# Preparing the first cross-attention batch inside the last self-attention batch, and moving small DVE work

**Profile.** The page is one execution under the profiler, slowest core; times in us unless marked ns, Lnnn a source line. Parts: engine busy times, 40 slices in busy tenths (PEclk is TensorE's granted clock), DMA queues, the critical chain, the costliest instruction groups (busy, mean ns, idle before and its releaser), DMA issues.

```text
span 1838.7 us, 23434 instructions
## 1 busy us (share of the span) xinstructions
PE 1558.2 (85%) x6688; PEld 675.0 (37%) x6688; DVE 1069.2 (58%) x2107; ACT 882.3 (48%) x1157; POOL 463.4 (25%) x755
## 2 busy tenths in 40 slices
PE   3379898989999989558888988888899788899999
PEld 1122233233323223222333433333343355566766
DVE  3057777787777777437777777777778110112120
ACT  1157777677777877213545455554555300122221
POOL 2431606052341500173243342514411000000000
PEclk9689999999999999766989889999999989999999
DMA  3233122140303130033332323333231256400000
GB/s 144 63 66 75 53 52 77 29 99 25 77 28 75 37 66 1 34 108 108 102 97 79 90 75 96 94 98 97 52 96 30 59 130 155 115 12 23 17 17 23
DMA packets 99817, 127.51 MB, mean 69 GB/s; under 512 B 9328, under 2 KB 85808, under 8 KB 98448
## 3 DMA queue, kind: packets, MB, share of 16 engines
q1 hardware_dynamic: 95248, 117.26, 23.4%
q10 hardware_dynamic: 4480, 9.18, 2.0%
HBM read 91.41 MB, written 35.00 MB: 69 GB/s over the span
## 4 chain that ended last, share of the span: by engine, by line
PE 65%; DVE 12%; issue 7%; ACT 5%; DMA 4%; POOL 4%; SPq 2%; ACTq 0%; DVEq 0%; POOLq 0%
PE psum L566 10%; PE psum L670 6%; PE psum L837 6%; PE psum L828 6%; PE psum L696 6%; PE psum L682 5%; DVE SS L1326 4%; PE psum L660 3%; PE psum L537 3%; PE psum L549 3%; PE psum L647 2%; PE psum L556 2%; PE psum L579 2%; PE psum L778 2%; DVE mx L1425 2%
## 5 line engine op out<-in xcount | busy, mean ns | idle before, releaser
L1326 DVE SCALAR_TENSOR_TENSOR SS<-psum,cs,G 128x512 f32<-128x512 f32 x512 | 357.2, 744 | 160.6 <-ACT G L878 157.8
L1425 DVE TENSOR_REDUCE mx<-psum 128x1 f32<-128x512 f32 x512 | 334.7, 688 | 117.2 <-PE psum L670 113.2
L958 ACT ACTIVATE PP<-psum 128x1024 f32<-128x1024 f32 x256 | 259.7, 1021 | 218.2 <-PE psum L682 201.5
L566 PE MATMUL psum<-PP,v 128*64 128x512 f32 x1024 | 281.6, 629 | 46.1 <-ACT acc L908 42.4
L884 ACT ACTIVATE PP<-SS 128x1024 f32<-128x1024 f32 x256 | 269.2, 1051 | 34.5 <-DVE SS L1326 34.5
L878 ACT ACTIVATE G<-psum,cs 128x512 f32<-128x512 f32 x256 | 175.8, 687 | 144.9 <-PE psum L556 140.8
L670 PE MATMUL psum<-heads 96*128 96x512 bf16 x512 | 195.3, 415 | 56.7 <-DVE mx L1425 53.6
L682 PE MATMUL psum<-heads 99*128 99x512 bf16 x508 | 162.2, 404 | 13.2 <-issue 11.4
L696 PE MATMUL psum<-PP,vx 128*32 128x512 f32 x1024 | 143.0, 632 | 5.2 <-ACT PP L958 5.2
L670 PEld LDWEIGHTS psum<-heads 96*128 96x128 bf16 x512 | 51.4, 101 | 243.4 <-DVE mx L1425 194.4
L1384 DVE TENSOR_TENSOR xs<-psum,xs 128x512 f32 (+1 forms) x16 | 11.1, 692 | 181.0 <-PE psum L837 181.0
(11 more groups left out here) (187 smaller groups left out, 1941.7 us busy)
## 6 DMA issues: line engine op xcount, KB each, us to landing
scr_xk<-part SPq DMA_DIRECT2D x96, 128.0 KB
heads<-scr_xk SPq DMA_DIRECT2D x32, 384.0 KB, 4.1
sq<-scr_n SPq DMA_DIRECT2D x32, 256.0 KB
heads<-scr_q SPq DMA_DIRECT2D x32, 256.0 KB, 5.8
heads<-scr_k SPq DMA_DIRECT2D x32, 256.0 KB, 6.6
v<-in_mask SPq DMA_DIRECT2D x8, 1024.0 KB, 4.9
scr_k<-part SPq DMA_DIRECT2D x48, 128.0 KB
scr_xq<-part SPq DMA_DIRECT2D x48, 128.0 KB
```

The costliest lines, as they stand in the source:

```text
L566: last = nc.tensor.matmul(ACC[64 * half:64 * half + 64], v1[:, par, kb, h], PP[:, kb // 2, 2 * (kb % 2) + half], start=(kb == 0), stop=(kb ...
L958: nc.scalar.activation(PP[:, kb % 2, 2 * p:2 * p + 2], psum[:, 2 * p:2 * p + 2], ACT.Exp, scale=float(XD) ** -0.5).then_inc(xexp_done, 1)
L1326: vec.scalar_tensor_tensor(SS[:, kb % 2, half], PAIR[kb % 2][half][:], cs[:, half, h:h + 1], G[:, kb % 2], ALU.mult, (ALU.add, ALU.subtrac ...
L1425: vec.tensor_reduce(mx[:, i % NB, 4 * g + i // NB:4 * g + i // NB + 1], MAXB[i % 2], AX.X, ALU.max, negate=True).then_inc(m_done, 1)
```

**Starting point.**

- median of 3 runs: 1836.08 us (1834.8 to 1837.88)
- the profiled execution's own time: 1840.55 us
- its span: 1838.7 us
- PE busy: 1558.2 us (85%)
- DVE busy: 1069.2 us (58%)
- ACT busy: 882.3 us (48%)
- POOL busy: 463.4 us (25%)
- chain that ended last: PE 65%, DVE 12%, issue 7%, ACT 5%, DMA 4%, POOL 4%

**Reference program.**

```python
# self: 8 heads, two score maps each
G = jnp.tanh(delta_gain * (L1 - L2))
A1 = softmax(L1 + G); A2 = softmax(L2 - G)
y = (A1 - lambda_full * A2) @ v          # then an RMS norm per head, @ Wo.T + bo
...
# cross: 16 heads of 16
scores = where(mask == 0, -1e9, Q @ K.T / sqrt(16))
x = softmax(scores) @ V                  # then @ w_o.T
...
x = x + attn(layernorm(x)); x = x + xattn(layernorm(x), ctx, mask); x = x + ffn(layernorm(x))
```

**Patch.**

- The last self batch has its own list of jobs (one psum bank, `SELF_LAST`), and the other job bank carries ten jobs of the cross attention in ten of its slots (`AHEAD_SLOTS`): keys, values, queries and the transposed rows of batch 0, and a key job of batch 1. DVE's statistics, normalisation and count of masked entries of batch 0 and Pool's splitting of queries and keys lie in that batch too, and so do the transfers, but for the keys, whose rows are still in use.
- What is left between the stages is the maxima of the first two groups, now through four psum banks, with the last head, the last output projection and the rows of batch 1 in between.
- In every cross batch Pool splits the maxima instead of DVE, and the mxT jobs stand half a slot later. DVE's sum of the mask, statistics and normalisation for the batch after next are cut in pieces over more slots.
- In every self batch, in the slots with `kb == 2`, the values (first block of a head) come after the job and the difference instead of before them.

```diff
+SELF_LAST = (
+    (2, "head", 7), (6, "head", 0), (10, "head", 1), (12, "yT", 0), (13, "yT", 1), (15, "head", 2), (18, "head", 3),
+    (20, "o", 0), (22, "o", 1), (24, "head", 4), (27, "head", 5), (30, "head", 6))
...
 CROSS_JOBS = (
-    (0, LATE, "mxT", 0), (1, LATE, "group", 3), (2, EARLY, "yT", 0), (2, LATE, "k", 1), (3, EARLY, "yT", 1),
-    (3, LATE, "q", 1), (4, LATE, "mxT", 1), (5, EARLY, "o", 0), (5, LATE, "group", 0), (6, LATE, "v", 0),
...
+    (0, LATE, "group", 3), (1, EARLY, "mxT", 0), (2, EARLY, "yT", 0), (2, LATE, "k", 1), (3, EARLY, "yT", 1),
+    (3, LATE, "q", 1), (4, EARLY, "o", 0), (4, LATE, "group", 0), (5, EARLY, "mxT", 1), (5, LATE, "o", 1),
...
+AHEAD_SLOTS = {1: 0, 3: 1, 5: 2, 7: 3, 11: 4, 17: 5, 19: 6, 21: 7, 23: 8, 28: 9}
...
             def self_sequence(b, par, jobs, before, more, others=None):
...
-                    if t >= LAG:
+                    if t >= LAG and kb != LAG:
                         self_values(T, b, par, t - LAG)
...
                     if t in jobs.slot:
                         job = jobs.slot[t]
                         self_job(job, jobs, *job_sequence(job, b, par))
+                    if others and t in others:
+                        cross_job(*CROSS_AHEAD[others[t]], others[t])
                     if t + 1 < TILES:
                         difference(T, par, t + 1)
...
+                    if kb == LAG:
+                        self_values(T, b, par, t - LAG)
...
+            def first_max_tile(s, i, masked):
+                k = 16 * s + i
+                if k >= 4:
+                    pe.wait_ge(m_done, FREE + k - 3)
+                o, head, t = bank[i % 4], 4 * s + i // NB, i % NB
...
-            pe.wait_ge(x_done, 1)
+            self_sequence(B - 1, 1, last, True, False, AHEAD_SLOTS)
...
# POOL, cross sequence
-                pool.wait_ge(xpv_done, at(b, 16, FREE))
-                place_values(3)
+                split_maxima(4 * b + 1, 1)
+                if not isinstance(b, int) or b:
+                    pool.wait_ge(xpv_done, at(b, 16, FREE))
+                    place_values(3)
...
                     cross_parts(1, b + 1, jobs.of["q", 1])
+                split_maxima(4 * b + 2, 2)
...
+                split_maxima(4 * b + 3, 3)
...
# DVE, cross sequence
-                    if kb == 0 and (one or g < 3):
-                        split_maxima(s + 1, (g + 1) % 4)
...
-                    if two and t == 4:
+                    if two and t == 3:
                         find_masked(b + 2)
+                    if two and t in (4, 5):
+                        sum_masked(b + 2, t - 4)
```

More of the change, by code:

```diff
@@ L67, with __init__ @@
 class Jobs:
-    def __init__(self, listed, used, keep=lambda kind, n: True):
+    def __init__(self, listed, used, keep=lambda kind, n: True, banks=2):
         self.slot, self.of, self.used = {}, {}, list(used)
@@ L74, in __init__ @@
             if keep(kind, n):
-                self.used[i % 2] = self.used[i % 2] + 1
-                self.of[kind, n] = self.slot[slot] = (kind, n, i % 2, self.used[i % 2])
+                k = i % banks
+                self.used[k] = self.used[k] + 1
+                self.of[kind, n] = self.slot[slot] = (kind, n, k, self.used[k])
     def each(self, kinds):
@@ L143, in schedule, with in_ahead @@
     sixth = Jobs(SELF_JOBS, middle(B - 3).used, lambda kind, n: kind not in AFTER_NEXT)
-    last = Jobs(SELF_JOBS, sixth.used, lambda kind, n: kind not in AFTER_NEXT and kind not in NEXT)
-    behind = Jobs(SELF_JOBS, last.used, lambda kind, n: (kind, n) in BEFORE)
+    last = Jobs(SELF_LAST, sixth.used, banks=1)
+    behind = Jobs(SELF_LAST, last.used, lambda kind, n: (kind, n) in BEFORE, banks=1)
     return ahead, second, first, middle, sixth, last, behind
+def in_ahead(kind, i, n):
+    return CROSS_AHEAD.index((kind, i, n))
 def at(turn, each, n):
@@ L240, in build @@
         vn = ysq
+        mf_half = acc[:, 2:4]
         zero = sb("zero", [P, 1])
@@ L451, in cross_transfers, with read_queries, read_keys @@
                             load_primitive(sp, i, i, two)
-            sp.wait_ge(layer_done, 1)
-            load_mask(0)
-            load_ctx(0)
+            def read_queries(g):
+                h = slice(4 * g, 4 * g + 4)
+                p0 = 0
+                for n in (3, 2, 1):
+                    sp.dma_start(qx[p0:p0 + n * XD, h], scr_xq[h, 0:n].rearrange("h j d s -> (j d) h s")
+                                 ).then_inc(xheads_ready, 16)
+                    p0 += n * XD
+            def read_keys(g):
+                h = slice(4 * g, 4 * g + 4)
+                sp.dma_start(kx[0:XK, h], scr_xk[h].rearrange("h j d s -> (j d) h s")).then_inc(xheads_ready, 16)
+            load_ctx(0)
+            sp.wait_ge(pv_done, NB + (B - 1) * TILES)
+            load_mask(0)
+            sp.wait_ge(xjob_read, in_ahead("v", 1, 0) + 2)
+            load_ctx(1)
+            sp.wait_ge(l_ps, 2 * (B - 1) * TILES)
+            write_parts(0, 0)
+            sp.wait_ge(xscr_written[0], 144)
+            read_queries(0)
+            read_queries(1)
+            write_parts(0, 1)
+            sp.wait_ge(xscr_written[1], 144)
+            read_queries(2)
+            sp.wait_ge(xheads_ready, 3 * 48)
+            sp.wait_ge(l_ps, 2 * B * TILES)
+            read_keys(0)
+            sp.dma_start(kx[XK:XK + 3], scr_one).then_inc(ones_loaded, 16)
             sp.wait_ge(mask_read, 1)
             load_mask(1)
[L458 to L467, removed]
+            sp.wait_ge(xheads_ready, 3 * 48 + 16)
+            read_keys(1)
+            sp.wait_ge(xheads_ready, 3 * 48 + 32)
+            read_keys(2)
+            shift_rows(0, 0, in_ahead("mxT", -1, 0))
             cross_transfers(0, cross_first(), True, True)
@@ L569, in self_values, with self_sequence @@
                 last.then_inc(pv_done, 1)
-            def self_sequence(b, par, jobs, before, more):
+            def self_sequence(b, par, jobs, before, more, others=None):
                 T = b * TILES
@@ L580, in self_sequence @@
                                          heads[r, 2 * par, h, :], start=True, stop=True).then_inc(l_ps, 1)
-                    if t >= LAG:
+                    if t >= LAG and kb != LAG:
                         self_values(T, b, par, t - LAG)
-                    elif before:
+                    elif t < LAG and before:
                         self_values(T - TILES, b - 1, 1 - par, TILES + t - LAG)
@@ L619, in _ @@
             self_sequence(B - 2, 0, sixth, True, True)
[L620 to L624, removed]
             def cross_job(kind, i, n, count):
@@ L739, in cross_sequence, with behind_job, ahead_job @@
                     units(True)
+            def first_max_tile(s, i, masked):
[3 more added lines that the diff above has]
+                o, head, t = bank[i % 4], 4 * s + i // NB, i % NB
+                last = nc.tensor.matmul(o, qx[0:XK, head, t * P:(t + 1) * P], kx[0:XK, head, :], start=True,
+                                        stop=not masked)
+                if masked:
+                    last = nc.tensor.matmul(o, identb[:], mnext[:, t], start=False, stop=True)
+                last.then_inc(m_ps, 1)
+            def behind_job(kind, i):
+                self_job(behind.of[kind, i], behind, B - 1, 1)
+            def ahead_job(kind, i, n):
+                cross_job(kind, i, n, in_ahead(kind, i, n))
             def cross_start(masked):
+                pe.wait_ge(s_done, 2 * FREE + 2 * B * TILES)
                 if masked:
                     pe.wait_ge(mnext_ready, 1)
[L744 to L748, removed]
+                pe.wait_ge(xheads_ready, 3 * 48 + 16)
+                for i in range(16):
+                    first_max_tile(0, i, masked)
+                    if i == 3:
+                        behind_job("head", 7)
+                ahead_job("mxT", -1, 0)
+                pe.wait_ge(xheads_ready, 3 * 48 + 32)
+                for i in range(16):
+                    first_max_tile(1, i, masked)
+                    if i == 5:
+                        behind_job("yT", 0)
+                        behind_job("yT", 1)
+                    elif i == 8:
+                        behind_job("o", 0)
+                    elif i == 11:
+                        behind_job("o", 1)
+                ahead_job("xT", 0, 1)
+                ahead_job("xT", 1, 1)
+                ahead_job("q", 0, 1)
+                ahead_job("count", 0, 0)
+                pe.wait_ge(m_done, FREE + 32)
+                pe.wait_ge(ones_loaded, 16)
                 pe.wait_ge(shift_ready, 16)
@@ L769, in _ @@
                 cross_start(True)
+            pe.wait_ge(job_read[0], 1 + behind.used[0])
+            pe.wait_ge(xjob_read, len(CROSS_AHEAD) + 1)
             cross_sequence(0, cross_first(), True)
@@ L927, in self_sequence @@
                         evacuate_job(job, job_sequence(job, b, par)[1])
+                    if others and t in others:
+                        kind, i, n = CROSS_AHEAD[others[t]]
```

(126 more changed lines are left out.)

95 lines of the change are left out of this document (50 added, 45 removed).

**Forecast.** Between the stages only a chain was taken to bound the kernel; in self batches other than the last, PE. Sum: 1836 - 55 (gap) + 9 (last self batch) - 7 (values' order) - 17 (cross batches) = 1766 us, range 1738 to 1796.

**Effect.** Faster: a run takes 3.3% less time than it did.

The changed kernel takes 1772.95 us (median, 1771.16 to 1777.95) against 1835.44 us for the kernel before on the same chip: a ratio of 0.9667, 95% interval 0.9639 to 0.9696. The profiled execution of the changed kernel took 1772.42 us, with a span of 1770.6 us.

What follows compares the result with a forecast made beforehand.

Steps and rivals of the forecast that it cites:

- the gap between the stages: Between self and cross attention: 103 us of chained work shrink to 48 us by moving into the last self batch, saving 55 us.
- the last self batch: Last batch of self attention: ten more jobs cost 11 us, less 2 us from the new order, 9 us in all.
- the order of the values: Self attention's last batch: moving 1.08 us of values from between ACT's copy and the next difference saves 7 us.
- the cross loop: Cross batches: without DVE's maxima split and one-piece mask sum, a third of PE's 54 us wait returns, 17 us.
- the keys: Between the stages: their 4 us transfer cannot start before the last self scores and takes some 6 us with its issue.
- The 2 us: Last self batch: the new order of the values takes 2 us off the 11 us that ten more jobs add.
- The other side: Cross attention: Pool splits too late for transposes, 32 groups wait 3 us each, 96 us, ending near 1860 us; slower 0.03.

**Why the prediction was right on the time and wrong on its parts.**

Forecast were 1766 us, within 1738 to 1796; measured 1772.95 us. That the total came so close is partly luck. Against the spans of the two profiles the cross attention fell 19.5 us more than forecast, while the gap between the stages (2.5 us), the last self batch (2.2), the order of the values (12.2, seen in batches 0 to 6) and the start of the program (4.7) came out worse by 21.6 us together.

**The main cause.** Two savings make the result. First, the preparation of the first cross batch no longer stands alone between the stages: from the last self exponential to the first cross one it is now 52.4 us instead of 104.9. With the cross loop put back to its old form, and this start kept, the kernel was still 38 us faster than the one before. Second, the cross loop fell from 596.4 to 559.9 us, and with it PE's wait in the loop for DVE to empty the two banks of row maxima, from 50.4 to 13.0 us. The larger part of this is the split of the maxima into three bf16 parts, done by four operations on 16 columns, which moved from DVE to Pool: with the split alone put back on DVE, the loop took 29.0 us more. Nearly all of that is DVE's tiny operations standing still behind Pool: with the split on DVE and Pool's two 3.6 us mask operations a batch cut to 16 columns, the loop was only 1.7 us longer than in the changed kernel (561.6 us). This was shown in the changed kernel's order of jobs, where the split's steps took 72.5 us on DVE; in the kernel before they took 54.1 us, held in the same way. There the split was probably worth less than 29 us; how much, no run shows. Doing DVE's work for the batch after next in one piece again cost 11.9 us. PE itself is busy 9 us less in the loop, at a granted clock of 0.96 instead of 0.93; it is so too with the split back on DVE (515.4 us at 0.96), so this part is not the split's, and which of the other changes brings it was not shown.

**The gap between the stages: right.** The 103 us between the last values of the self attention and the last maxima ahead of the cross attention were to become 48, 55 less; measured from the last self exponential to the first cross one, 104.9 us became 52.4, 52.5 less. The wrong size within it was the keys: forecast to be there 6 us after the last self scores, which end at 765.7 us, they landed at 777.4 us, 11.7 us after, and held the first maxima until then. Not the scores in the old rows but the queue set that: 18 writes of parts, issued at some 0.6 us each, the last of which landed at 769.0 us, and then a transfer of queries until 772.8 us stood ahead of them.

**The last self batch: right.** Ten jobs of the cross attention in it were to make it 11 us longer and the new order of the values 2 us shorter; it is 11.2 us longer. The 2 us did not come.

**The order of the values: wrong.** The sum had 7 us for it. The step that failed is that, in the last batch, taking 1.08 us of values out of the chain between ACT's copy and the next difference shortens the slot. That reading was of a batch with light slots, and the change fills exactly that batch with ten jobs: PE is now busy 75.5 of its 81.5 us, against 61.9 of 70.3 before. The last batch took 80.7 us with the old order and 81.5 us with the new. That the filled slots end the chain is the likely reason; it was not tested apart. In the other batches the forecast was that the wait only moves to the head job; it did (37.5 us at the values, 31.4 us at the head job), but these batches were some us longer with the new order (575.4 against 568.2 us on one chip). With the old order put back, the kernel took 1764.42 us against 1774.35 us on one chip.

**The cross loop: the right wait, half its size, without its main cause.** The forecast gave back a third of PE's 54 us of waiting for DVE's two banks, 17 us. Of these 54 us, 50.4 lay in the loop; they fell to 13.0 us, and the loop lost 36.5 us. The third had no working behind it. The forecast had the split and the mask's sum as what blocks DVE, but not that DVE's split was itself held up by Pool. On their own the split's four operations are short: the medians are 0.17 us each. But the rows of totals and means hid a few that took 20 times as long, as the mean of 652 ns for a cast of 16 columns in the stretch from 800 to 960 us of the kernel before should have said. In the kernel before, six of the 32 third steps took 3.52 us each, and every one ended 0.03 us after a Pool operation that was already running when it began.

The Trainium skill has this rule: by "SBUF — State Buffer" (Who interferes with whom), DVE's `cast`, `copy` and `tensor_scalar` in their two-port modes share a port pair with GpSimd, whoever issues first keeps it for the whole instruction, and `tensor_reduce` never contends on this chip. The traces here agree: casts of 0.17 us last 3.17 and 3.57 us behind Pool, while the reductions of the maxima keep a mean of 688 ns in the loop with Pool busier than before.

**The other side.** The risk named was that Pool splits too late for the transposes, 3 us for each of 32 groups, 96 us. It is small: in the cross loop PE waits six times for Pool's parts, 3.7 us in all.

**What was not in the sum.** The start of the program grew by 4.7 us. Setting three rows of the keys to one takes 6.9 us on either engine; it moved from DVE in the gap to Pool at the program's start. There it seems out of the way, but it holds DVE. The timeline of the kernel after (start us, us, engine, line):

```profile
12.37 6.92 POOL L1135 MEMSET heads<- 3x8192 bf16 x1
...
14.00 5.33 DVE L1376 TENSOR_SCALAR scalars<-scalars 128x8 f32<-128x8 f32 x1
...
19.36 0.23 DVE L1377 TENSOR_SCALAR cs<-scalars 128x8 f32<-128x8 f32 x1
```

The same operation on 8 columns took 0.17 us before. Now it takes 5.33 and ends 0.04 us after Pool's memset, and the chain of waits of the start runs through it. The start lasts 109.8 to 112.7 us in all nine traces with this memset on Pool, against 106.3 us before. That the memset is the cause was read from the trace; no run moved it.

**What to carry to other kernels.**

Before small work is sized by its operations' medians, look at the longest of the group and at what the other engine of the DVE and Pool pair did just then: here a cast of 16 columns took as long as Pool's 2048-column operation beside it. Small work is worth moving off DVE where it collides with long Pool operations, and shortening these paid nearly the same here, 27 of 29 us (by leaving out work; whether shifting them in time would do it was not run). And a chain read in a stretch with light slots has to be read anew once the same change fills the slots.

**What the runs showed of the hardware.**

- A DVE cast of 128x16 (0.17 us alone) that starts while Pool's 3.60 us tensor operation runs ends 0.02 to 0.03 us after it (3.17 and 3.57 us). So does a subtraction of 128x16 with both inputs in SBUF behind a shorter Pool operation (1.12 us instead of 0.17). It holds against a Pool memset, which reads nothing, for a DVE tensor_scalar of 128x8 too (5.33 us instead of 0.17).
- Not every DVE operation is held: under the same memset a copy and two tensor_scalars of one column (128x1) took 0.15 us each.
- The reductions out of psum are not held: two of them, 1.34 us together, ran while Pool's 0.61 us and 1.16 us operations did, and their mean was 687 to 688 ns in every kernel, the longest 694 ns.
- The same split on Pool takes 0.20 to 0.22 us a step, hardly more than DVE's 0.17 when nothing holds it.
